# Order of VectorE's and GpSimd's work in an attention and FFN kernel, FFN weight turns behind the last output products, filler transpositions

## The edit

VectorE's and GpSimd's `group` get another order; in the opening `x_stats(1)`, `x_power(1)`, the third query normalisation and `x_normalise(1)` come ahead of the first scores, and the third quarter of qT is made in step 0 on all engines; VectorE scales the last head's probabilities; the last output products come ahead of the weight turns; the FFN weight pieces and the clip scales run a step or more earlier; residual adds 0 and 2 move from GpSimd to VectorE; and TensorE gets filler transpositions (8, 8 and 12 ahead of the FFN, 6 and 6 in place of 10 in step 0). The diff, with the semaphore declarations left out:

```diff
--- before.py
+++ after.py
@@ -340,7 +341,7 @@
             for k in range(4):
 
                 if k < 3:
-                    sp.wait_ge(res_ready, k + 1)
+                    sp.wait_ge(res_ready[k], 1)
                 else:
                     sp.wait_ge(res_last, 1)
                 sp.dma_start(out_dram[:, 4 * k:4 * k + 4, :], res[:, 4 * k:4 * k + 4, :]).then_inc(stored, 16)
@@ -401,8 +402,10 @@
             power(kn2[:, :], rk[:, :], 0, 3, lambda: held(pool, k_n2, 2, pool_passed), k_clamp, k_rk, False)
             pool.wait_ge(ld_null, 16)
             pool.tensor_copy(bias[:, :, 0:1], nb[:, :].unsqueeze(2)).then_inc(null_column, 1)
-            for q in range(4):
+            for q in range(3):
                 q_power(q, q)
+            x_power(1)
+            q_power(3, 3)
 
             def normalise(pair):
 
@@ -415,17 +418,17 @@
             def group(s):
                 if s.quarter is not None and s.quarter >= 4:
                     q_power(s.quarter, s.quarter % 4)
-                if s.first and s.g == 0:
-                    x_power(1)
-                if 1 <= s.at <= GB * B:
-                    normalise(heads(s.at - 1)[2:4])
                 if s.g == 2 and s.prev is not None:
                     y_power(s.prev)
+                if 1 <= s.at < GB * B:
+                    normalise(heads(s.at - 1)[2:4])
+                if s.at == GB * B:
+                    normalise(heads(s.at - 1)[2:3])
                 if s.g == 2 and s.next is not None:
                     k_power(s.next)
                 if s.live:
                     normalise(heads(s.at)[0:2])
-                if s.g == 3 and s.b + 2 < B:
+                if s.g == 1 and s.b + 2 < B:
                     x_power(s.b + 2)
                 if s.b == B - 1 and s.g == 1:
                     pool.wait_ge(n_done, s.b)
@@ -439,10 +442,8 @@
                 pool.wait_ge(last_ready, 2 * (k + 1))
                 pool.tensor_tensor(hT[:, IT - 1, 512 * k:512 * k + 512], last_gate[:, k % 2, :], last_up[:, k % 2, :],
                                    ALU.mult).then_inc(last_done, 1)
-            for k in range(3):
-                pool.wait_ge(scaled, k + 1)
-                pool.tensor_tensor(res[:, 4 * k:4 * k + 4, :], res[:, 4 * k:4 * k + 4, :], X[:, 4 * k:4 * k + 4, :],
-                                   ALU.add).then_inc(res_ready, 1)
+            pool.wait_ge(scaled, 2)
+            pool.tensor_tensor(res[:, 4:8, :], res[:, 4:8, :], X[:, 4:8, :], ALU.add).then_inc(res_ready[1], 1)
 
 
         @block.scalar
...
@@ -665,10 +666,10 @@
                 last.then_inc(mlp_t, 1)
                 pe.wait_ge(mlp_a, 2 * layer + 2)
 
-            def keep_busy(count):
+            def keep_busy(count, ps):
 
                 for _ in range(count):
-                    pe.transpose(misc[:, 0:P], ident[:, :], ident[:, :])
+                    pe.transpose(ps[:, 0:P], ident[:, :], ident[:, :])
 
@@ -694,9 +695,9 @@
             q_make_first(3)
             pe.wait_ge(null_a, 2)
             pe.wait_ge(kT_ready, 1)
-            keep_busy(6)
+            keep_busy(6, misc)
             qT_make(1)
-            keep_busy(6)
+            keep_busy(6, misc)
 
             def w_turn(k):
 
@@ -798,7 +799,10 @@
             def turn(at, i):
 
                 g, par, h = heads(at)[i]
-                pe.wait_ge(normed, 2 * g + 2)
+                if g == H * B - 1:
+                    pe.wait_ge(last_normed, 2)
+                else:
+                    pe.wait_ge(normed, 2 * g + 2)
                 if g > 1:
                     pe.wait_ge(pT_ready, g - 1)
                 for k, c0 in enumerate((KEYS1 + 1, P + 2, 1)):
@@ -818,9 +822,12 @@
                 if summed is not None:
                     values(summed)
                 if s.at == 0:
-                    keep_busy(10)
+                    qT_make(2)
+                    keep_busy(6, misc)
                 if s.live:
                     scores(s, 1, masked)
+                if s.at == 0:
+                    keep_busy(6, misc)
                 if turned is not None:
                     turn(turned, 0)
                     turn(turned, 1)
@@ -835,7 +842,8 @@
                         pe.wait_ge(kv_ready, s.next + 1)
                     if s.g == 3:
                         pe.wait_ge(kT_ready, s.next + 1)
-                    qT_make(s.quarter)
+                    if s.quarter > 2:
+                        qT_make(s.quarter)
                 if s.made is not None:
                     if s.made % 4 == 0:
                         if s.first:
@@ -845,14 +853,15 @@
                 if turned is not None:
                     turn(turned, 2)
                     turn(turned, 3)
+                if summed is not None:
+                    y_products(summed)
+                if s.g == 1 and s.prev is not None:
+                    y_null(s.prev)
                 if s.at == GB * B + 1:
                     for k in range(3):
                         w_turn(k)
                     down_scale_turn()
-                if summed is not None:
-                    y_products(summed)
-                if s.g == 1 and s.prev is not None:
-                    y_null(s.prev)
+                    keep_busy(8, q_ps)
                 if s.quarter is not None:
                     pe.wait_ge(qT_ready, s.quarter + 1)
                 if s.g == 0 and s.prev is not None:
@@ -879,7 +888,9 @@
             def ffn():
 
                 yT_make(B - 1)
+                keep_busy(8, q_ps)
                 over_partitions(0)
+                keep_busy(12, q_ps)
                 pe.wait_ge(w_a, 4)
                 for k in range(4):
                     pe.wait_ge(xq_ready, k + 1)
@@ -1044,11 +1055,15 @@
             q_norm2(1, 1)
             q_normalise(0, 0, q_ps0[0])
             dve.sem_inc(yT_ready, 1)
+            dve.wait_ge(ld_x, 16)
+            x_stats(1)
             q_norm2(2, 2)
             qT_evac(0, 0, 0)
             q_normalise(1, 1, q_ps0[1])
             q_norm2(3, 3)
             qT_evac(1, 1, 0)
+            q_normalise(2, 2, q_ps0[2])
+            x_normalise(1)
 
             def ffn_weights(h):
 
@@ -1127,74 +1142,99 @@
                     dve.tensor_scalar(yn[:, t, :], y_out(t), omv[:, t, 0:1], ors[:, t:t + 1],
                                       ALU.subtract, ALU.mult).then_inc(y_norm, 1)
 
-            def yT_evac(m):
+            def yT_scale(m):
 
                 dve.wait_ge(yT_done, m + 1)
                 dve.tensor_scalar(yT[:, m * N:m * N + N], qT_ps[:, 0:N], gout[:, 0:1], None, ALU.mult)\
                    .then_inc(yT_ready, 1)
+
+            def yT_absmax(m):
+
                 dve.wait_ge(yT_ready, m + 2)
                 dve.tensor_reduce(ymax[:, m:m + 1], yT[:, m * N:m * N + N], AX.X, ALU.max,
                                   apply_absolute_value=True).then_inc(y_max, 1)
 
+            def clip_scales():
+
+                dve.wait_ge(sig_exp, 1)
+                dve.tensor_scalar(sig[:, :], sig[:, :], 1.0, None, ALU.add).then_inc(sig_ready, 1)
+                dve.wait_ge(sig_ready, 1)
+                dve.reciprocal(sig[:, :], sig[:, :]).then_inc(sig_ready, 1)
+
+            def last_normalise():
+
+                _, par, h = heads(GB * B - 1)[3]
+                dve.wait_ge(inverted, 2 * GB * B)
+                for t, cols in ((1, slice(0, KEYS1)), (0, slice(KEYS1, KEYS1 + KEYS0))):
+                    dve.tensor_scalar(prob[:, par, h, cols], prob[:, par, h, cols], rrow[:, par, h, t:t + 1],
+                                      None, ALU.mult).then_inc(last_normed, 1)
+
             def group(s):
                 if s.first:
                     dve.wait_ge(ld_bias[s.g], 16 * 2)
+                if s.g == 2 and s.prev is not None:
+                    if s.live:
+                        y_stats(s.prev)
                 if s.live:
                     score_pair(heads(s.at)[0:2])
                 if s.g == 0 and s.b > 1:
-                    yT_evac(s.b - 2)
-                if s.g == 2 and s.prev is not None:
-                    y_stats(s.prev)
+                    yT_scale(s.b - 2)
                 if s.g == 2 and s.next is not None:
                     k_norm2(s.next)
                 if s.g == 1 and s.next is not None:
                     xT_split_low(s.next, s.next % 2)
-                if s.g == 0 and s.next is not None and not s.first:
-                    x_normalise(s.next)
-                if s.quarter is not None:
+                if s.quarter is not None and s.quarter > 2:
                     q_normalise(s.quarter, s.quarter % 4, q_ps0[s.quarter] if s.quarter < 4 else q_ps)
+                if s.at == 0:
+                    qT_evac(2, 2, 0)
+                if s.g == 2 and s.live and s.prev is not None:
+                    y_normalise(s.prev)
                 if s.at >= 2:
                     oT_copy(s.at - 2)
-                if s.first and s.g == 0:
-                    dve.wait_ge(ld_x, 16)
-                    x_stats(1)
                 if s.live:
```

(47 more changed lines are left out.)

## What the kernel has to compute

```python
# x [8, 256, 128] f32; 16 heads of 64, one shared key/value head, one null key/value
xn = ln(x, g_norm);  q = xn @ Wq;  k, v = split(xn @ Wkv)      # null key/value put in front of both
q = l2norm(q) * q_scale;  k = l2norm(k) * k_scale
sim = 8 * q @ k.T + relative_bias + null_bias                  # the bias comes from a small MLP over the offset
attn = softmax(where(causal and mask, sim, -big))              # 256 queries x 257 keys a head
y = ln((attn @ v) @ Wout, g_out)
# FFN with fake quantisation: ONE absmax over all of y, one over all of h
xq = quant8(y, sigmoid(clip_x));  gate = xq @ quant8(w_gate).T;  up = xq @ quant8(w_up).T
h = quant8(silu(gate) * up, sigmoid(clip_down));  out = x + h @ quant8(w_down).T
```

## Where the time went without the edit

| what | value |
|---|---|
| median of the runs | 320.58 us |
| profiled execution, its own time | 319.06 us |
| its span | 317.3 us |
| busy over the span: PE, DVE, ACT, POOL | 84%, 76%, 71%, 66% |
| busy from 80 to 240 us: PE, DVE, ACT, POOL | 154.81, 130.00, 130.98, 125.49 us |
| granted clock, 0 to 48 us; 48 to 272; 272 to 282; 282 to 300; 300 to 317.3 | 0.89; 1.00; 0.75; 0.76; 0.62 |
| starts of two FFN products in a row, around 288 us; around 293 us | 0.43 us; 0.22 us apart |
| GpSimd's three residual adds | 1.44 us at 307.88, 2.48 us for two at 310.68 |

### One profiled run, no edit

How to read it: one execution, slowest core, us unless ns; L and a number is a source line. 1 busy time by engine, 2 the same in 40 slices (tenths; PEclk the granted TensorE clock), 3 DMA queues, 4 the chain that set the end, 5 groups by cost and what they waited for, 6 DMA issues and landing times.

```text
span 317.3 us, 7259 instructions
## 1 busy us (share of the span) xinstructions
PE 265.6 (84%) x2145; PEld 207.5 (65%) x2146; DVE 241.7 (76%) x972; ACT 226.2 (71%) x771; POOL 209.5 (66%) x397
## 2 busy tenths in 40 slices
PE   0666699999999999999999999999999998736352
PEld 0335488888778787878787878778878876521042
DVE  3887548887887788787878887888788766548995
ACT  1365378898879887987887888778878876416661
POOL 2785467778778877878787878887876865011413
PEclk9999589999999999999999999999999999956957
DMA  6368000000000000000000000000000020000005
GB/s 138 82 165 223 2 1 2 1 2 1 2 3 0 2 3 2 0 3 1 2 0 3 2 2 2 0 3 1 2 2 2 1 70 1 2 0 0 0 0 139
DMA packets 13083, 6.89 MB, mean 22 GB/s; under 512 B 1953, under 2 KB 12913, under 8 KB 13042
## 3 DMA queue, kind: packets, MB, share of 16 engines
q1 hardware_dynamic: 12466, 6.13, 7.8%
q10 hardware_dynamic: 576, 0.26, 0.4%
HBM read 5.31 MB, written 1.07 MB: 20 GB/s over the span
## 4 chain that ended last, share of the span: by engine, by line
PE 62%; DVE 19%; issue 5%; ACT 2%; POOL 0%; DVEq 0%; POOLq 0%; ACTq 0%
PE bank L776 15%; PE bank L805 11%; PE bank L793 11%; PE bank L746 9%; DVE score L1104 5%; PE bank L641 5%; PE bank L657 4%; DVE hmax L1212 2%; DVE oT L1254 2%; DVE yn L1127 2%; DVE oT L1095 2%; DVE prob L1239 1%; PE bank L753 1%; DVE ost L1118 1%; PE bank L627 1%
## 5 line engine op out<-in xcount | busy, mean ns | idle before, releaser
L521 ACT ACTIVATE prob<-score,negmax 128x258 f32<-128x258 f32 (+1 forms) x256 | 114.6, 452 | 32.8 <-DVE negmax L1104 32.4
L412 POOL TENSOR_SCALAR prob<-prob,rrow 128x258 f32<-128x258 f32 (+1 forms) x256 | 108.6, 442 | 44.2 <-DVE rrow L1112 41.5
L1104 DVE CUSTOM_DVE_ANT_0 score<-bank,bias 128x258 f32<-128x258 f32 (+1 forms) x256 | 76.6, 354 | 29.3 <-PE bank L776 26.5
L531 ACT COPY pT<-bank 128x384 f32<-128x384 f32 x128 | 57.8, 477 | 15.2 <-PE bank L805 15.2
L776 PE MATMUL bank<-kT,qT 64*128 64x258 f32 (+1 forms) x512 | 60.9, 357 | 2.3 <-DVE negmax L1104 1.9
L776 PEld LDWEIGHTS bank<-kT,qT 64*128 64x128 f32 x512 | 45.2, 190 | 18.2 <-DVE negmax L1104 9.5
L805 PE MATMUL bank<-ident,prob 128*128 128x128 f32 x384 | 55.1, 280 | 1.0 <-ACT pT L531 1.0
L369 POOL TENSOR_TENSOR rq<-qn,neghalf 128x8 f32<-128x8 f32 x32 | 54.1, 1692 | 2.7
L805 PEld LDWEIGHTS bank<-ident,prob 128*128 128x128 f32 x384 | 43.5, 142 | 9.8 <-issue 1.9
L793 PE MATMUL bank<-pT,val 128*64 128x256 f32 (+1 forms) x512 | 48.7, 332 | 0.9 <-ACT pT L531 0.8
L521 ACT ACTIVATION_READ_ACCUMULATOR prob<-score,negmax 128x1 f32 x256 | 49.0, 191 | 0.0
(11 more groups left out here) (159 smaller groups left out, 339.3 us busy)
## 6 DMA issues: line engine op xcount, KB each, us to landing
bias<-relative_table SPq DMA_DIRECT2D x8, 256.0 KB, 5.0
out_dram<-prob SPq DMA_DIRECT2D x4, 256.0 KB, 2.9
X<-in_x_dram SPq DMA_DIRECT2D x1, 896.0 KB, 12.0
prob<-in_L_cond_Wq_dram SPq DMA_DIRECT2D x1, 512.0 KB, 5.3
wout<-in_L_cond_Wout_dram SPq DMA_DIRECT2D x1, 512.0 KB, 13.2
prob<-in_L_ffn_w_down_dram SPq DMA_DIRECT2D x1, 176.0 KB, 2.5
X<-in_x_dram SPq DMA_DIRECT2D x1, 128.0 KB, 4.7
prob<-in_L_ffn_w_gate_dram SPq DMA_DIRECT2D x1, 128.0 KB, 2.1
```

The source lines that it names most:

```text
L412: pool.tensor_scalar(prob[:, par, h, cols], prob[:, par, h, cols], rrow[:, par, h, t:t + 1], 1.0, ALU.mult, ALU.mult).then_inc(normed, 1)
L521: act.activation(prob[:, par, h, cols], score[:, h % 4, cols], ACT.Exp, scale=-1.0, bias=negmax[:, par, h, t:t + 1], accum_out=rowsum[:, p ...
L531: act.copy(pT[:, h % 4, :], trans_ps[h % 2][:, 0:3 * P]).then_inc(pT_ready, 1)
L1104: dve.tensor_tensor_reduce(score[:, h % 4, c0:c0 + w], ps[:, c0:c0 + w], bias[:, h, 0:w], -1.0, -3.0 * NEG, ALU.add, ALU.min, negmax[:, pa ...
```

## Forecast, written ahead of the run

TensorE was taken to bound the kernel over the batches. Savings of 5.9 + 2.5 + 3.0 + 0.5 - 0.9 = 11.0 us, taken as 10 for new waits, gave 310.5 us, range 307.5 to 315.

## Timing with the edit

New time over old: 0.968, so faster.

The changed kernel takes 310.28 us (median of four runs, 309.52 to 311.57) against 320.49 us: the ratio is 0.968, with a 95% interval from 0.964 to 0.973. The profiled execution took 309.61 us, its span is 307.8 us; before it was 317.3 us. The prediction was 310.5 us.

What follows compares the result with a forecast made beforehand.

Steps and rivals of the forecast that it cites:

- the clip scales: In the flush before the FFN: taking the clip scales off the chain of waits saves 0.3 us.
- the place of the last output products: In the flush: these products, waiting until 277.00 us behind the weight turns, go ahead of them, saving about 2.7 us.
- The opening: Before the batches: an earlier qT third-quarter copy lets VectorE reach the second group's scores near 33.1, not 35.67 us: 2.5 us less.
- The batches: In the repeated groups: reordering VectorE's work removes TensorE's waits before output products and query transposes, saving up to 5.9 us.
- the two waits that the profile showed: In the batches: output products wait 3.3 us for yn, query transposes 2.6 us for a query product; both can go.
- one microsecond for new waits: Taken off the 11.0 us sum, leaving 10, for savings that turn into waits for ScalarE or GpSimd.
- way to a slower kernel: GpSimd waits for y_aggr, TensorE's turns come 1.5 us late, xn stalls x transposes, filler delays FFN: about 322.5 us; slower 0.03.
- The flush: Before the FFN: last output products go ahead of weight turns, about 2.7 us, and clip scales leave the chain, 0.3 us.
- The filler: Ahead of the FFN: a faster clock for the first FFN products may give 1 us or cost as much; counted 0.5.
- The end: At the last residual adds: two adds come to VectorE, about 0.6 us each, one stays on GpSimd: about 0.9 us lost.

## Review

### Why the prediction was right, and where it was off

The time came out at 310.28 us for 310.5 forecast, but not by the terms forecast. The main cause is that TensorE, which has one fixed order and bounds the kernel, waits less for VectorE in three stages: 2.58 us less in the opening, 3.35 us in the batches and 3.46 us in the flush, where put back alone the opening cost 3.1, the order of the batches 3.3 and the place of the last output products 2.0 us by the medians, each good to about a microsecond. In the flush, the stretch from the last group's scores to the FFN, a clock that no longer falls is part of the gain. Starts of TensorE's instructions in the two profiled executions give the whole account of the span (317.3 to 307.8 us):

| stage | before | after | difference | forecast |
|---|---|---|---|---|
| up to the first scores | 25.38 | 25.91 | +0.53 | 0 |
| first scores to the third group's | 19.44 | 16.86 | -2.58 | -2.5 |
| third group to the last | 215.63 | 212.28 | -3.35 | -5.9 |
| last group to the y statistics | 19.03 | 16.41 | -2.62 | -2.7 |
| y statistics to the first FFN product | 7.65 | 6.81 | -0.84 | -0.3 |
| first FFN product to the second absmax | 14.77 | 14.19 | -0.58 | -0.5 |
| second absmax to the end of the last add | 11.81 | 11.90 | +0.09 | +0.9 |
| last store | 3.59 | 3.44 | -0.15 | 0 |

**The opening (forecast 2.5 us) was right in its mechanism, and its size fell within what executions differ by.** The third quarter of qT is ready early, TensorE's 3.67 us wait goes, and VectorE reaches the second group's scores when its `wql` is done. With the opening alone put back the kernel took 313.39 us, 3.1 more, and the lead went through the batches unchanged (212.35 and 212.28 us). In six traces with the changed opening this stage took 15.8 to 17.4 us, against 19.44 in the kernel before and 18.82 with the opening put back, so against that trace of the kernel before it could have come out between 2.1 and 3.6 us less; that it was 2.58 is partly luck. The 0.53 us lost ahead of it is not the change's: VectorE was already 0.52 us later at its first query reduction (16.60 against 16.08 us), ahead of every piece that moved.

**The batches (forecast 5.9 us) gave 3.35 us: this is the step that failed.** It summed the two waits that the profile showed and took them to be free, and never followed one of the moves, that of the x statistics and their inverse root from the fourth group to the second. The two waits did go: the first group's step fell from about 7.9 to 7.15 us in batches 2 to 6 (7.30 in batch 2). But the move put 0.7 us of VectorE's work ahead of the query norm and 0.9 us of GpSimd's ahead of the query's inverse root; through `rq`, `yn`, the key product and the qT copy this comes back as 1.08 us of TensorE's time in the third group, whose step grew from 7.95 to 8.26 us in batches 1 to 5. Batch 6, the first without x statistics, has 7.17. With these two calls alone back in the fourth group the step is 7.17 or 7.18 us in batches 1 to 6 and the kernel takes 306.89 us, 3.4 less than the changed one. Of that, 2.6 us are the batches', not the 5.4 us that the five waits sum to, which is the same error once more: from the fourth group the work makes `rq` late in the next, and the first group's step grows to 7.72 us. Yet with it there the batches are 5.98 us shorter than before, near the 5.9 forecast: what the forecast lacked is the price of moving the x statistics. With the whole order of the batches put back the kernel took 313.53 us and both old waits returned; 3.3 us is what the order as changed is worth. The prediction's one microsecond for new waits was of the right kind and too small. Its way to a slower kernel, GpSimd waiting for the y statistics and TensorE's turns late by 1.5 us, did not occur: in batch 3 GpSimd takes up the y inverse root as soon as the query's is done (133.89 us), and no turn of the probabilities waits for GpSimd. GpSimd is late there through the x inverse root that it now computes first.

**The flush (forecast 3.0 us with the clip scales) gave 3.46 us, but the credit was given wrongly.** Of the 3.46 us, 0.54 belong to the filler, since without it the stretch from the y statistics to the first FFN product takes 7.35 us; the other 0.30 us are as much as the clip scales were forecast to give, though y transposes at full clock, 0.25 us quicker, are in it too. The prediction put the rest down to the place of the last output products. With the weight turns ahead of them again, and all else as changed, the kernel took 312.24 us: 2.0 more. In the trace 1.29 us of that is their place and 0.6 a fallen clock. Another 1.96 us of the gain came with VectorE's weight quantisation a step earlier, after which hardly a turn waits; 1.1 of them are the output products and those of the null value behind them, which took 2.65 us at a fallen clock before and 1.54 us with the turns ahead of them again. On the other side of the account 0.63 us were lost: the first weight piece now stands ahead of the last group's scores (0.94 us of reduction), and TensorE waits 0.41 us for them. The scaling of the last head, the clip scales and the earlier weight pieces were never put back alone, so their shares are read from the traces only.

**The filler (forecast 0.5 us, between 1 back and 1 lost) helps, by the trace, and by 1.1 us.** Without it the granted clock from 272 to 282 us is 0.66 instead of 1.00, the first FFN products are 0.43 instead of 0.22 us apart, and the stretch is 1.1 us longer: 0.54 us of it ahead of the first FFN product and 0.58 behind. The timed runs (310.44 against 310.28 us, each with a spread of 2 to 3 us) leave it open.

**The end (forecast 0.9 us lost) lost 0.09 us.** The prediction charged VectorE 0.6 us for each of two adds and named 1.08 us of waiting in the last; how 0.9 us lost comes of these it doesn't say. The two took 0.69 and 1.26 us, and the last add became 0.94 us shorter. It overlooked that in the kernel before the fourth part's quantisations were held up as well: three took 2.19 us of the chain while GpSimd's first add ran, and 1.19 us without it. With all adds back on GpSimd those 2.2 us and a last add of 1.69 us returned, and the stretch was 11.81 us against 11.90. What is paid in adds is saved in waiting.

The forecast was near because errors met, which is luck: 2.55 us too much for the batches, of which it had set aside 1 us unnamed, against 0.6 us too little for the filler and 0.8 us too dark an end. The medians differ by 10.2 us, the two traces by 9.5; the profiled execution of the kernel before (319.06 us) was quicker than all its timed runs.

### What to carry to other kernels

A wait that a reordering removes is worth its length only until the next engine's chain ends last, so follow every piece that is moved, the small ones too: two calls worth 0.7 and 0.9 us a batch cost 2.6 us where the whole change brought 9.5. Compare the two traces by the steps between the same instruction of successive groups; a repeated pattern that changes in the one batch that lacks a piece of work names that piece. Work taken from GpSimd to VectorE in a stretch where both work from SBUF to SBUF costs little if GpSimd was holding VectorE up anyway.

### What the runs showed of the hardware

- A GpSimd add of 512 elements (1.26 us or more) stops VectorE, but only some of its work. Instructions that read and write SBUF alone, the quantisation and the add, wait until it ends (1.27 to 2.28 us for three, 0.69 to 1.69 us for one), while those that read PSUM beside it keep their 0.6 us. The Trainium skill, SBUF — State Buffer (Who interferes with whom), calls it an exclusive lock on a shared port pair: a `tensor_scalar` can take it in its two-port modes, and a `tensor_tensor` with both inputs in SBUF contends with GpSimd's reads. By that rule, the traces agree: the last add ended 0.54 us behind GpSimd's, a little under its own length, rather than running slower beside it.
- Filler transpositions held the granted clock at full speed: 1.00 from 272 to 282 us with 28 of them, 0.66 without, where TensorE idled 1.32, 1.23 and 2.32 us. The Trainium skill, TensorE: Matmul & The Clock Gate (Part 4: PE-mode transpose), says that transpose mode does not count as busy in the same way. Here the measurement decides: these f32 transpositions, which the profile lists as MATMUL, did hold it.
- The same opening did not always take the same time. In six traces with it, from the first scores to the third group's, it was 15.8 to 17.4 us; the granted clock between 36 and 42 us was 0.87 in the quickest and 0.50 in the slowest, 0.68 in the changed kernel's own (16.86 us). TensorE had idled 2.86 or 2.87 us just before in each of them; eight score products behind that took 0.93 us in three and 1.66 us in the other three. The first scores of these traces came between 25.3 and 27.3 us, and the stretch from the last add to the end of the span was 3.4 to 4.8 us in the eight traces: the wait for the last store to land was 2.7 us in the changed kernel's and 4.0 us in that of the kernel without filler. None of this follows the edits, so differences of a microsecond between medians should be read stage by stage from the traces.
